# Causal attention scores by key without mask products: GpSimd writes zeros into the exponentials instead

## What was changed

`scores_t` no longer issues the four mask products of a head. GpSimd gets a new function, `cap_exponentials`, run in the order of heads: it waits for the head's second group of exponentials, selects zeros into two diagonal blocks (2 x 128 columns of 128 partitions), waits for the third group and does the same for the other two. `attend` waits for GpSimd's count of the quad's last head and no longer for ScalarE's. The scores by query keep their mask products, and the shared order is as it was.

```diff
--- before.py
+++ after.py
@@ -296,6 +296,7 @@
         s_x = [sem("x0_loaded"), sem("x1_loaded")]
         s_stg = [sem(f"stage{i}_loaded") for i in range(NSTG)]
         s_centre = sem("centring_loaded")
+        capped = tally("exponentials_masked")
         s_wf = [sem("ternary0_loaded"), sem("ternary1_loaded")]
         s_pw = [sem(f"pieces{n}_written") for n in range(4)]
         s_mrow = [sem("maxima_rows0_placed"), sem("maxima_rows1_placed")]
@@ -1060,9 +1061,8 @@
                     o = 0
                     for j in tiles:
                         w = (4 - j) * P
-                        nc.tensor.matmul(banks[b][:, o:o + w], K[0:99, h, j * P:(j + 1) * P], Q[0:99, h, j * P:CH],
-                                         start=True, stop=False)
-                        last = nc.tensor.matmul(banks[b][:, o:o + P], maskb[:], identb[:], start=False, stop=True)
+                        last = nc.tensor.matmul(banks[b][:, o:o + w], K[0:99, h, j * P:(j + 1) * P], Q[0:99, h, j * P:CH],
+                                                start=True, stop=True)
                         o += w
                     last.then_inc(*mm.tick(("st", g, i_)))
 
@@ -1077,8 +1077,7 @@
                         pe.wait_ge(*ones_set.upto("v"))
                     for pr in range(2):
                         pe.wait_ge(*v_ready.upto(2 * PN.index(n) + pr))
-                    for i_ in range(3):
-                        pe.wait_ge(*ex.upto((4 * q + 3, i_)))
+                    pe.wait_ge(*capped.upto(4 * q + 3))
                     claim(6, o_sb, q)
                 w = (4 - j) * P
                 for hh in range(4):
@@ -2096,6 +2095,16 @@
                 h_, l_ = flat(Wh[name])[:, c:c + m], flat(Wl[name])[:, c:c + m]
                 nc.gpsimd.tensor_tensor(l_, stg[:, j % NSTG, 0:m], h_.bitcast(F32), ALU.subtract).then_inc(*w_split.tick(j))
 
+            def cap_exponentials(g):
+
+                pt = L1["PTa" if g // 4 % 2 == 0 else "PTb"][:, g % 4, :]
+                pool.wait_ge(*ex.upto((g, 1)))
+                v = pt[:, 0:1024].rearrange("p (b n) -> p b n", b=2)[:, :, 0:P]
+                nc.gpsimd.affine_select(v, v, [[0, 2], [1, P]], ALU.is_ge, 0.0, base=0, channel_multiplier=-1)
+                pool.wait_ge(*ex.upto((g, 2)))
+                v = pt[:, 896:1152].rearrange("p (b n) -> p b n", b=2)
+                nc.gpsimd.affine_select(v, v, [[0, 2], [1, P]], ALU.is_ge, 0.0, base=0, channel_multiplier=-1).then_inc(*capped.tick(g))
+
             def split_job(j):
 
                 name, c, m, _src = JOBS[j]
@@ -2229,6 +2238,8 @@
                         .then_inc(*blank_set.tick("tokens"))
                 elif op == "qk" and tile(it[1])[0] == 0:
                     rotate(it[1])
+                elif op == "st":
+                    cap_exponentials(it[1])
                 elif op == "mid":
                     u = it[1]
                     pool.wait_ge(*p_m.upto(u))
```

## The program it belongs to

```python
# _L1_attn_ref, for each of 2 sequences and 16 heads (S = 512, HEAD_DIM = 16)
scores = jnp.einsum('bhqd,bhkd->bhqk', q, k)
scores = jnp.where(causal, scores, -jnp.inf)
probs = jax.nn.softmax(scores, axis=-1)
attn = jnp.einsum('bhqk,bhkd->bhqd', probs, v)

# _L1_ffn_ref: the same attention on other weights (scaled by 1/sqrt(HEAD_DIM)), then
x = residual + h @ Wo.T
moe_out = _moe(rmsnorm(x).reshape(-1, hid), Wr, Wg, Wu, Wd)   # top 2 of 8 experts
```

## Where the time went without the edit

| what | before |
|---|---|
| measured time, median of 3 | 665.9 us (665.82 to 666.68) |
| the profiled execution: its own time, its span | 664.28 us, 662.5 us |
| TensorE, VectorE, ScalarE, GpSimd busy, share of the span | 85%, 71%, 47%, 36% |
| products of the masks by key (L1065) | 256, 219 ns each by the records, 320.7 to 517.2 us |
| exponentials of head 53 (ACT L1371) | 488.61 to 489.97 us |
| exponentials of heads 56 to 59 | the last ends at 511.05 us |
| result of the experts' first block leaves (DMA out<-ys,rows) | 552.66 us |

### Its profile

How to read it: one execution, slowest core, us unless ns; L and a number is a source line. 1 busy time by engine, 2 the same in 40 slices (tenths; PEclk the granted TensorE clock), 3 DMA queues, 4 the chain that set the end, 5 groups by cost and what they waited for, 6 DMA issues and landing times.

```text
span 662.5 us, 10975 instructions
## 1 busy us (share of the span) xinstructions
PE 566.3 (85%) x3694; PEld 407.5 (62%) x3694; DVE 470.4 (71%) x1046; ACT 308.9 (47%) x569; POOL 238.5 (36%) x225
## 2 busy tenths in 40 slices
PE   1777789979598899997899988987978789999993
PEld 1634357768376788884455554453545478888882
DVE  5789976796775476858778778768782467777760
ACT  2747332314232323552466645544546656666660
POOL 2667556646564433665200010010034101433333
PEclk9989899979787999996799999999999899999997
DMA  6232700000321000079444221300016796112220
GB/s 182 80 85 64 244 0 1 1 0 1 91 65 32 1 1 22 23 242 286 114 139 137 67 65 34 97 2 2 2 43 256 251 413 197 18 19 26 25 24 5
DMA packets 27404, 55.60 MB, mean 84 GB/s; under 512 B 4998, under 2 KB 19878, under 8 KB 24742
## 3 DMA queue, kind: packets, MB, share of 16 engines
q1 hardware_dynamic: 22886, 50.49, 23.7%
q0 software_dynamic: 4080, 4.22, 3.8%
q10 hardware_dynamic: 384, 0.20, 0.1%
HBM read 43.04 MB, written 15.51 MB: 88 GB/s over the span
## 4 chain that ended last, share of the span: by engine, by line
PE 21%; DMA 15%; DVE 10%; issue 6%; POOL 4%; ACT 1%; POOLq 1%; ACTq 0%; DVEq 0%; SPq 0%
DMA out<-ys,xga 7%; PE bank L823 5%; DVE small L1816 5%; DMA out<-ys,rows 5%; PE bank L1036 4%; PE bank L1063 3%; PE bank L1086 3%; PE bank L817 2%; DMA sorted_rows<-rows,slot_i 2%; POOL sorted_rows L2255 1%; PE bank L1038 1%; DMA out<-ys,xgc 1%; PE bank L1065 1%; DMA rows<-sorted_rows 1%; POOL P3c L2235 1%
## 5 line engine op out<-in xcount | busy, mean ns | idle before, releaser
L1816 DVE TENSOR_REDUCE small<-bank 128x1 f32<-128x256 f32 (+3 forms) x256 | 107.6, 484 | 8.7 <-PE bank L1038 7.8
L2078 DVE TENSOR_TENSOR wl<-wall,wh 128x1024 fp32r<-128x1024 f32 x46 | 56.3, 1224 | 24.1 <-ACT wh L1517 21.9
L1036 PE MATMUL bank<-Ks,Qs 96*128 96x256 bf16 (+3 forms) x256 | 66.0, 325 | 8.6 <-DVE small L1816 7.0
L1063 PE MATMUL bank<-Qs,Ks 99*128 99x512 bf16 (+3 forms) x256 | 58.4, 305 | 2.6 <-ACT PTa L1371 1.5
L1371 ACT ACTIVATE PTa<-bank 128x512 f32<-128x512 f32 (+1 forms) x96 | 43.5, 530 | 32.6 <-PE bank L1065 30.4
L1371 ACT ACTIVATE PTb<-bank 128x512 f32<-128x512 f32 (+1 forms) x96 | 43.7, 530 | 27.0 <-PE bank L1065 26.6
L1038 PE MATMUL bank<-maskb,identb 128*128 128x128 bf16 x256 | 55.0, 233 | 0.0
L1063 PEld LDWEIGHTS bank<-Qs,Ks 99*128 99x128 bf16 x256 | 25.2, 99 | 43.9 <-issue 23.4
L1517 ACT CAST wh<-wall 128x1024 fp32r x46 | 48.0, 1043 | 2.8 <-issue 1.8
L1320 ACT ACTIVATE sg<-bank 128x512 f32<-128x512 f32 (+1 forms) x28 | 16.7, 598 | 69.7 <-PE bank L823 69.6
L2242 POOL TENSOR_TENSOR X<-X,XA 128x1024 f32<-128x1024 f32 x2 | 4.7, 2367 | 117.8 <-DVE XA L1856 117.8
(11 more groups left out here) (353 smaller groups left out, 1538.9 us busy)
## 6 DMA issues: line engine op xcount, KB each, us to landing
wall<-e_pack SPq DMA_DIRECT2D x8, 1536.0 KB, 9.9
Ks<-pieces SPq DMA_DIRECT2D x48, 128.0 KB, 2.7
Qs<-pieces SPq DMA_DIRECT2D x48, 128.0 KB, 2.7
stg<-w_pack SPq DMA_DIRECT2D x18, 256.0 KB, 2.8
pieces<-P SPq DMA_DIRECT2D x9, 512.0 KB, 5.3
wf<-t_pack SPq DMA_DIRECT2D x12, 256.0 KB, 2.7
sorted_rows<-blank_pack SPq DMA_DIRECT2D x1, 2967.0 KB, 12.3
xga<-sorted_rows SPq DMA_DIRECT2D x1, 1419.0 KB, 18.2
```

What stands on the lines that cost most here:

```text
L1036: nc.tensor.matmul(banks[b][:, o:o + w], Q[0:96, h, i * P:(i + 1) * P], K[0:96, h, 0:w], start=True, stop=False)
L1063: nc.tensor.matmul(banks[b][:, o:o + w], K[0:99, h, j * P:(j + 1) * P], Q[0:99, h, j * P:CH], start=True, stop=False)
L1816: last = nc.vector.tensor_reduce(mxv[:, i, h:h + 1], banks[b][:, o:o + w], AX.X, ALU.max, negate=True)
L2078: nc.vector.tensor_tensor(weight_part("l", i, half), wall[:, bass.ds(place + half * KC * EI, KC * EI)], weight_part("h", i, half).bitcast( ...
```

## Forecast, written ahead of the run

TensorE was taken to set the pace in attention, GpSimd's in-order queue to delay the end. 665.9 - 8.5 gained + 10 given back = about 667.5 us, range 661 to 674; chance of slower 0.47.

## On the chip

Run time went up by 1.0%.

The changed kernel takes 674.2 us (median of 10 executions, 668.75 to 677.73) against 666.4 us before (10 executions, 665.32 to 669.85). The ratio over the executions is 1.0102 (the quotient of the two medians alone would be 1.0117), 95% interval 1.0068 to 1.0136: 6.8 us slower. The profiled execution took 672.08 us with a span of 670.3 us; TensorE was busy 84%, VectorE 71%, ScalarE 46%, GpSimd 43%.

A forecast was written before the change was run, and what follows sets the result against it.

The forecast's parts named there:

- the place of the loss: End of attention: selects of heads 56 to 59 stand behind GpSimd's second put, ending at 521.5 to 523.5 us.
- the gain: TensorE in attention up to head 53: mask products removed, 54 x 0.23 = 12.4 us, of which 8.5 us counted.
- What was given back: End of attention: quad 15's products start near 529.6 us instead of 519.61; after slack, 8.5 to 10.5 us lost.
- 1 us more for the clock: After TensorE's wait at the end: perhaps 1 us more lost if idle TensorE returns at a lower clock.
- 1.6 us of slack: Output projection and experts' blocks after attention: the old kernel waited 1.6 us for the sorted rows, absorbing some delay.
- The first set of indirect DMAs: GpSimd's first put waits for head 53's exponentials and select, so it starts about 1.7 us later.
- cheap because GpSimd was idle: Selects on idle GpSimd: 0.4 to 0.8 us each, up to 1.6 us a head, below the 2.3 to 2.8 us pace.
- The strongest way to the other side: TensorE recovers nearly all 12.4 us, selects quick as a copy, only about 8.5 us given back: 662 us; faster: 0.33.

## Review

### Why the prediction was right about the direction and the place of the loss, and wrong about the gain

The forecast was slower, 667.5 us with a range of 661 to 674; the measured median is 674.2 us, just above it. The kernel before was measured anew beside it, at 666.4 us where the forecast started from 665.9; by the ratio of 1.0102 the changed kernel comes to 672.7 us on the forecast's scale, inside the range. The step that failed is the gain: 8.5 us were counted as saved by the missing products, and 2.6 us came out.

**The main cause.** The selects of the last eight of the 64 heads stand in GpSimd's queue behind the second set of indirect DMAs, which it issues until 515.97 us, while their exponentials were ready before 509 us; TensorE waits 10.8 us for the first four heads' and still has three heads, their exponentials and the last quad in front of it. Selects for these eight heads alone, with every mask product kept, made the kernel 9.1 us slower (ratio 1.0137). With the last eleven heads put back to mask products and the rest of the change in place it was 2.6 us faster than before (0.9961). Together that is +6.5 us, and the whole change measured +6.8 us. The first select behind that set starts at 515.98 us, 0.01 us after the set's last issue and 17.6 us after its head's exponentials had ended (498.37 us), so GpSimd took its instructions in order. The Trainium skill, Perfetto Trace Analysis, section Per-engine timelines, states this as a rule ("ACT/DVE/GPSIMD are strict FIFO"), and the trace agrees.

**What was given back: right in size, in part by luck.** The prediction had the products with values of the last four heads start at 529.6 us, told as if nothing had been gained before them, and 8.5 to 10.5 us given back, 1 us more for the clock. With the 3.1 us that the changed kernel was ahead at head 53 added, they start at 529.95 + 3.1 = 533.0 us, 3.4 us later than forecast. Each select was cheaper than allowed for (0.41 us; four heads took 2.9 us, where 3.6 to 5.6 were allowed). The other way went the clock: from the products of heads 56 to 59 to those of heads 60 to 63 10.8 us pass, where 8.2 passed before, with the first part at 1.2 GHz. But 2.7 us of the delay were gone by the experts' first block (the prediction had 1.6 us of slack there): the last four heads' products are 10.3 us later than before, the first block's result 7.6 us (548.86 for 541.2 us). In the trace of the kernel before this part also holds 3.4 us at a granted clock of 0.50, from 525.7 us, where the changed kernel was back at 1.00 from 525.3 us. So two misses stood against each other. By the runs the loss is 9.1 to 9.4 us, within the forecast.

**The first set of indirect DMAs: the mechanism was there, the size about right.** It was to start 1.7 us later for waiting for head 53's exponentials and select. It starts at 487.93 us, 0.46 us behind that head's selects; with the last eleven heads put back it started at 485.32 us. So 2.6 us.

**What was gained: the step that failed.** The prediction counted 12.4 us of products removed and 8.5 us of that as time. With the last eleven heads put back, which takes the loss at the end away, 2.6 us net came out. Three things are in the difference:

- Four mask products' slots are 0.23 us a head, and even in the quiet stretch, where TensorE had no idle time, only 0.17 us a head came out (2.50 to 2.33 us). What TensorE's weight loads waited for grew there on ScalarE's side, 9 times and 3.4 us in all for exponentials where it had been 3 times and 1.9 us; that this is what held back the rest is likely, but not shown by a run. The waits of weight loads for VectorE's row maxima grew too, from 29 times and 13.3 us to 37 times and 17.7 us between 320 and 505 us, but none of them lies in the quiet stretch. The waits in the quiet stretch, kernel after and then before:

```profile
PEld bank L1064 <- ACT PTa L1370: 2.3, 6, 0.6
PEld bank L1064 <- ACT PTb L1370: 1.1, 3, 0.6
```

```profile
PEld bank L1063 <- ACT PTa L1371: 1.3, 2, 0.6
PEld bank L1063 <- ACT PTb L1371: 0.6, 1, 0.6
```

- Behind head 28 little comes out. With only heads 28 to 52 changed, which removes 5.7 us of products, no difference in time could be measured (ratio 0.9984, 0.9957 to 1.0012, so 2.9 us at the most). There the norms, projections and routing of finished sequences go through VectorE, and TensorE waits: in that run's trace 1.3 us came out between heads 28 and 44, and a stretch at the low clock took 1.1 us of it back.
- The selects aren't free. Added for heads 0 to 52 with all products kept they cost 2.2 us (1.0033), where the prediction had them cheap because GpSimd was idle. An idle engine was looked at for its own time only. Beside a select, VectorE instructions of 0.16 to 0.18 us took 0.25 to 0.42 us, and the chain of small ones that ends in a wait of TensorE got longer (0.65 to 1.23 us). That is the only direct effect that the trace shows, with no wait of TensorE for a select; most of the delay in it comes with stretches at a granted clock of 0.50, and whether the longer waits caused those stays open. The Trainium skill, GPSIMD Engine Reference, section Specifications, has GpSimd's interfaces to SBUF shared with VectorE, with contention where VectorE reads two SBUF inputs or is in a two-port mode; the stretched instructions with two SBUF inputs agree (`mtok<-small,mtok`, 0.17 to 0.42 us). A cast with one input was stretched too, from 0.17 to 0.40 us at the longest; whether it was in a two-port mode the runs don't tell. A reciprocal with one input, started 0.11 us into a select, took its 0.18 us. The stretched ones ended within some 0.03 us of the end of the select beside which they had started.

**The clock in the attention stage.** The kernel before ran from 325 to 524 us at a granted clock of 1.00. The changed kernel fell to 0.50 twice before the long wait at the end: from 395.6 us, in a wait of TensorE for VectorE of 1.41 us where it had been 0.65, and from 453.6 us. That wait, then the windows after and before:

```profile
395.98 0.59 PE L1049 MATMUL bank<-identb,mtok 128*12 128x128 bf16 x4 [1.41 <-DVE mtok L1829]
```

```profile
395.00:402.00 7.00, 5.92 (x28) 2.38 (x28) 5.68 (x16) 2.40 (x6) 0.77 (x2) 0.54 0.27 79
```

```profile
395.00:402.00 7.00, 5.58 (x57) 2.70 (x54) 6.41 (x27) 3.79 (x8) 0.00 (x0) 1.00 0.29 78
```

28 products in 7 us instead of 57, or 24 instead of 39 without the mask products of both passes; the changed kernel was nearly 5 us ahead here, so the two windows don't hold the same work. The exponentials of head 28 were 4.84 us ahead of the kernel before, those of head 32 only 3.21 us. So 1.6 us of the gain went there.

It isn't the missing products alone that do it: the kernel with the selects of heads 0 to 52 added and all products kept fell to 0.50 at 403 us as well and lost 1.95 us between the same heads. But it is also not settled that selects or missing products cause it every time, since the executions of one and the same kernel differ too: of the ten with the last heads put back, those at a mean granted clock of 0.943 took 659.7 to 659.9 us, and those at 0.936 to 0.938 took 662.6 to 664.1 us.

At a like clock the kernel with the last heads put back gained more than 2.6 us: nine executions at 0.936 to 0.943 had a median of 662.6 us, the eight of the kernel before at 0.938 to 0.942 one of 666.6 us. So part of what the missing products gave seems to go back in time at the low clock; how much, and why the clock falls more often, stays open.

**The strongest way to the other side** was that all 12.4 us came out and 8.5 us were given back, 662 us. The second half was nearly so, the first was not. With the terms measured by runs of their own, 2.6 us gained and 9.1 us given back, the forecast's sum gives 672.4 us, where 672.7 us were measured on its scale.

### What to carry to other kernels

An engine that is idle on average is still a queue: before work is given to it, look at what stands in front of it at the point where the consumer needs the last piece, above all indirect DMAs, which held GpSimd for ten microseconds a set here, and 5.2 us more while it waited for the first set to land. If the place can't be changed, leave the old way for the last pieces: with eleven of 64 heads left as they were, the change was worth 2.6 us instead of costing 6.8. Products taken from TensorE were worth at most 0.17 of their 0.23 us a head here, where it had no waits, and half of that or less where it had.

### What the runs showed of the hardware that was not expected

- A select of zeros on 128x256 f32 on GpSimd took 0.408 us at the median, as much as a plain copy of the same size (0.40 us).
- GpSimd's selects stretched small VectorE instructions of 0.16 to 0.18 us to 0.25 to 0.42 us, each until the select beside it ended, while the long reductions from PSUM went on at their pace (0.55 us for 128x384, beside a select or not): in the quiet stretch the selects for heads 8 to 28 delayed the kernel by 0.01 us in all.
- A wait of 10.8 us brought TensorE to 1.2 GHz (granted 0.50), and it stayed there for some 5 us of full work; eight products took 1.91 us for 1.05.
- With the second put placed later, single issues of an indirect DMA took 1.42 and 1.83 us instead of 0.97. The cause stays open.
